# Layer 0 of a DLRM cross tower in high and low parts, with pair products a group ahead

**Profiler page.** How to read it: one execution, slowest core, us unless ns; L and a number is a source line. 1 busy time by engine, 2 the same in 40 slices (tenths; PEclk the granted TensorE clock), 3 DMA queues, 4 the chain that set the end, 5 groups by cost and what they waited for, 6 DMA issues and landing times.

```text
span 671.8 us, 10383 instructions
## 1 busy us (share of the span) xinstructions
PE 652.2 (97%) x2906; PEld 499.1 (74%) x2906; DVE 512.8 (76%) x1330; ACT 460.8 (69%) x1604; POOL 461.5 (69%) x437
## 2 busy tenths in 40 slices
PE   4899999999999999999999999999999999999998
PEld 3576768677797777768688686867779777777877
DVE  4389888889836788888883689888984678888880
ACT  3275869687745777869583595968774577786971
POOL 6788797978754587878783469797865468644540
PEclk9899999999999999999999999999999999999999
DMA  7528824050310321414140040504032032130000
GB/s 188 138 66 236 228 45 138 9 137 11 102 45 3 100 48 48 99 23 124 20 127 7 20 122 8 140 8 137 12 96 52 2 99 49 48 98 0 1 0 1
DMA packets 45967, 47.64 MB, mean 71 GB/s; under 512 B 17686, under 2 KB 30213, under 8 KB 45782
## 3 DMA queue, kind: packets, MB, share of 16 engines
q1 hardware_dynamic: 39279, 43.15, 23.1%
q0 software_dynamic: 5664, 1.38, 2.6%
q10 hardware_dynamic: 967, 2.46, 1.3%
HBM read 40.40 MB, written 5.24 MB: 68 GB/s over the span
## 4 chain that ended last, share of the span: by engine, by line
PE 93%; DMA 3%; SPq 1%; ACT 1%; POOL 1%; DVE 1%; issue 1%; ACTq 0%
PE ring L625 21%; PE ring L626 21%; PE ring L627 21%; PE cur_ps L664 14%; PE aux L683 5%; PE aux L677 5%; PE aux L695 2%; PE aux L643 1%; PE aux L700 1%; DMA eg<-tables,idx 1%; POOL eg L327 1%; PE cur_ps L652 1%; SPq L257 1%; DMA x_by_field<-eg 1%; DMA z<-x_by_field 1%
## 5 line engine op out<-in xcount | busy, mean ns | idle before, releaser
L373 ACT ACTIVATE prod<-ring,xr 128x128 f32<-128x128 f32 x1472 | 413.7, 375 | 128.5 <-PE ring L627 119.1
L522 DVE SCALAR_TENSOR_TENSOR prod<-ring,xr,prod 128x128 f32<-128x128 f32 x1024 | 285.9, 343 | 108.6 <-PE ring L627 87.8
L625 PE MATMUL ring<-w1hi,chi 128*128 128x512 f32 (+1 forms) x640 | 304.5, 476 | 0.9 <-DVE clo L508 0.9
L626 PE MATMUL ring<-w1lo,chi 128*128 128x512 f32 (+1 forms) x640 | 249.6, 390 | 0.0
L627 PE MATMUL ring<-w1hi,clo 128*128 128x512 f32 (+1 forms) x640 | 249.6, 390 | 0.0
L327 POOL DMA_INDIRECT eg<-tables,idx x177 | 191.5, 1082 | 48.9 <-issue 48.1
L625 PEld LDWEIGHTS ring<-w1hi,chi 128*128 128x128 f32 x640 | 120.5, 188 | 49.6 <-issue 22.1
L626 PEld LDWEIGHTS ring<-w1lo,chi 128*128 128x128 f32 x640 | 121.0, 189 | 47.6 <-issue 21.6
L627 PEld LDWEIGHTS ring<-w1hi,clo 128*128 128x128 f32 x640 | 120.3, 188 | 25.9
L336 POOL TENSOR_TENSOR prod<-prod 128x512 f32<-128x512 f32 x64 | 94.5, 1477 | 51.6 <-DVE prod L522 51.5
L339 POOL TENSOR_TENSOR prod<-prod 128x512 f32<-128x512 f32 x64 | 88.2, 1379 | 43.0 <-DVE prod L522 39.2
(11 more groups left out here) (65 smaller groups left out, 238.1 us busy)
## 6 DMA issues: line engine op xcount, KB each, us to landing
z<-x_by_field SPq DMA_DIRECT2D x105, 240.0 KB, 5.2
a<-x_by_field SPq DMA_DIRECT2D x15, 240.0 KB
x_by_field<-eg SPq DMA_DIRECT2D x30, 110.0 KB
eg<-tables,idx POOLq DMA_INDIRECT x177, 2.6
w_sb<-w SPq DMA_DIRECT2D x1, 2496.0 KB, 9.9
xbd<-xr SPq DMA_DIRECT2D x128, 10.0 KB
s_sb<-w ACTq DMA_DIRECT2D x3, 640.0 KB, 10.5
x_by_field<-eg SPq DMA_DIRECT2D x15, 100.0 KB
```

The costliest lines, as they stand in the source:

```text
L373: ins = nc.scalar.activation(prod[:, t % 2, FQ * k + i, :], bank(t, q)[:, i * H:(i + 1) * H], ACT.Copy, scale=xr[:, g % 2, n, f:f + 1])
L522: ins = nc.vector.scalar_tensor_tensor(out=v, in0=bank(t, q)[:, i * H:(i + 1) * H], scalar=xr[:, g % 2, n, f:f + 1], in1=v, op0=ALU.mult, ...
L625: nc.tensor.matmul(o, chi[:, g % 2, c], w1hi[:, w], start=True, stop=False)
L626: nc.tensor.matmul(o, chi[:, g % 2, c], w1lo[:, w], start=False, stop=False)
```

**Old kernel.**

- time, median of 3 runs: 672.98 us
- the profiled execution's own time: 673.57 us
- its span: 671.8 us
- TensorE matmul busy: 652.2 us (97%)
- VectorE busy: 512.8 us (76%)
- GpSimd busy: 461.5 us (69%)
- ScalarE busy: 460.8 us (69%)
- mean DMA rate: 71 GB/s
- ring matmuls, three lines, 640 each: 804 us, summed one by one

**Reference program.**

```python
e = stack([tbl_f[ids[:, f]] for f in range(39)], axis=1)      # (512, 39, 16)
x0 = xk = e
for W in (f0, f1, f2):                                        # rows 39*39, 128*39, 128*39; 128 columns
    z = einsum('bfd,bgd->bfgd', x0, xk).reshape(b, f * g, d)
    xk = einsum('bpd,pm->bmd', z, W)
    outs.append(xk)
z = sum(concatenate(outs, axis=1), axis=-1)                   # (512, 384)
h = concatenate([z, dense_ctx], axis=1)
h = maximum(h @ W_top1 + b_top1, 0)                           # 400 -> 512
h = maximum(h @ W_top2 + b_top2, 0)                           # 512 -> 256
y = h @ W_top3
```

**Change tried.**

- For groups 4 to 15, ScalarE copies the products of pairs `z` to `zhi` in float32r, VectorE subtracts to get `zlo`, and three float32r matmuls per step replace the plain float32 one. The weights of layer 0 are split in the same way, once, in group 0. Groups 0 to 3 keep the plain float32 matmuls.
- `z` and `a3` have one buffer instead of two. From group 2 on, the products of pairs and the copies to `zhi` are made a whole group ahead (for group g+2 during group g); one copy and all four subtractions for g+1 are left in group g.
- The products of layer 1 have three buffers instead of two. The last join of tile t is issued behind the first VectorE turn of tile t+1, and `contract_d` and the copy of its result run two tiles behind.
- The block-diagonal x of group 0 is made by VectorE with a mask, not by eight transfers.
- Other places are retuned, gathers are spread in another way, and several buffers share memory.

```diff
 DVE_Q = [1, 3, 6, 8]
 NR = 6
+NPROD = 3
...
 
 PAIRS = [(0, 1), (1, 3), (3, 5), (5, 7)]
-Z_AFTER = (6, 7, 8, 9)
+
+
+WHOLE = 4
+Z_AFTER = [(9, 10, 11, 12), (6, 7, 8, 9), (0, 1, 2, 4)]
+Z_AHEAD_AFTER = [None, None, (10, 12, 13, 14), (8, 9, 13, 14)]
+ZHI_AHEAD_AFTER, ZHI_AFTER = (18, 20, 23), (None, None, None, 1)
+ZLO_AFTER = (0, 1, 2, 5)
+L0_AT = [(27, 29, 30, 32, 33, 35, 36), (20, 22, 23, 25, 27, 28, 29), (5, 8, 9, 11, 13, 15, 17), (8, 10, 12, 15, 17, 21, 22)]
+CHI_AFTER, CLO_AFTER, SUM_AFTER = [21, 18, 11, 14], [14, 12, 8, 10], [15, 14, 9, 12]
 R_AT, R_OUT_AFTER = 12, 7
-L0_AT = (20, 22, 23, 25, 26, 28, 29)
-CHI_AFTER, CLO_AFTER, SUM_AFTER = 18, 12, 14
-L2_AT, Z2_AFTER = 14, 8
-H1_AT, H1_AFTER = 17, 10
-H2_AT, H2_AFTER = 24, 14
-Y_AT, Y_AFTER = 31, 19
-
-HALF_Z_AFTER = (1, 2, 3, 4)
-HALF_R_AT, HALF_R_OUT_AFTER = 9, 6
-HALF_L0_AT = (8, 10, 11, 12, 13, 14, 15)
-HALF_CHI_AFTER, HALF_CLO_AFTER = 9, 6
-Z_AFTER_0 = (9, 10, 11, 12)
 R_AT_0, R_OUT_AFTER_0 = 23, 14
-L0_AT_0 = (27, 29, 30, 32, 33, 35, 36)
-CHI_AFTER_0, CLO_AFTER_0, SUM_AFTER_0 = 21, 14, 15
...
+S_AT, S_OUT_AFTER = 6, 4
...
+APART_AFTER = (5, 7, 8, 13)
+W0HI_AFTER, W0LO_AFTER = 12, 9
...
-        s_sb = sb("s_sb", [P, 2, F1, P])
-        w1_stage = s_sb[:, :, :, :].rearrange("p a f b -> p (a f b)")[:, 0:NF * H]
-        prod = sb("prod", [P, 2, NSLOT, H])
+        s_sb = sb("s_sb", [P, F1, P])
+        w1_stage = s_sb[:, :, :].rearrange("p f b -> p (f b)")[:, 0:NF * H]
+        prod = sb("prod", [P, NPROD, NSLOT, H])
...
+        own = sb("own", [P, TB])
...
-        a3 = sb("a3", [KP, 2, GC])
-        z = sb("z", [KP, 2, NJ, GC])
+        eg = sb("eg", [KP, 2, slots(0).stop * D])
+        a3 = sb("a3", [KP, GC])
+        z = sb("z", [KP, NJ, GC])
+        zhi = sb("zhi", [KP, NJ, GC], F32R)
+        zlo = sb("zlo", [KP, NJ, GC], F32R)
+        w0hi = sb("w0hi", [KP, NJ * H], F32R)
+        w0lo = sb("w0lo", [KP, NJ * H], F32R)
...
-                if g >= 2:
-                    sp.wait_ge(l0_mm, piece(g - 2, len(pieces(g - 2)) - 1))
-                    sp.wait_ge(aux_mm, AUX["R" if g > 2 else "R half", g - 2] + 1)
+                if g <= WHOLE:
+                    sp.wait_ge(l0_mm, piece(g - 1, len(pieces(g - 1)) - 1))
+                else:
+                    sp.wait_ge(zlo_done, (g - WHOLE) * len(PAIRS))
+                sp.wait_ge(aux_mm, AUX["R", g - 1, len(pieces(g - 1)) - 1] + 1)
                 sp.wait_ge(x_out, g * COPIES * 16)
-                sp.dma_start(a3[:, u, :], x_first(g, 0, GC)).then_inc(a3_in[u], 16)
+                sp.dma_start(a3[:, :], x_first(g, 0, GC)).then_inc(a3_in[u], 16)
                 for c, (lo, hi) in enumerate(PAIRS):
                     for j in range(lo, hi):
-                        sp.dma_start(z[:, u, j, :], x_dram[g, COPIES * j:COPIES * j + KP, :]).then_inc(b_in[u][c], 16)
+                        sp.dma_start(z[:, j, :], x_dram[g, COPIES * j:COPIES * j + KP, :]).then_inc(b_in[u][c], 16)
                 samples_apart(g)
...
+            def zhi_out(g, c):
+                lo, hi = PAIRS[c]
+                act.wait_ge(z_done, (g - 1 + len(FIRST)) * len(PAIRS) + c + 1)
+                if g > WHOLE:
+                    act.wait_ge(l0_mm, piece(g - 1, 0))
+                nc.scalar.activation(zhi[:, lo:hi, :], z[:, lo:hi, :], ACT.Copy).then_inc(zhi_done, 1)
...
-                if t >= 2:
-                    act.wait_ge(cur1_done, t - 1)
+                if t >= NPROD:
+                    act.wait_ge(cur1_done, t - NPROD + 1)
                 for k in range(len(ACT_Q)):
                     multiply(t, k)
                     at = n * len(ACT_Q) + k
...
+                        if at == W0HI_AFTER:
+                            nc.scalar.activation(w0hi[:, :], w0_sb[:, :], ACT.Copy).then_inc(w0hi_done, 1)
...
+                        for c in range(len(PAIRS)):
+                            if g + 1 >= WHOLE and at == ZHI_AFTER[c]:
+                                zhi_out(g + 1, c)
+                            if WHOLE <= g + 2 < NG and c < len(ZHI_AHEAD_AFTER) and at == ZHI_AHEAD_AFTER[c]:
+                                zhi_out(g + 2, c)
+                        if at == phase(g, CHI_AFTER):
                             chi_out(g + 1)
+                    if t >= 2 and k == S_OUT_AFTER:
+                        s_out(t - 2)
...
+            def first_samples_apart(n):
+
+                if n == 0:
+                    dve.wait_ge(const_in, 32)
+                dve.wait_ge(aux_out, AUX["R", 0, next(i for i, (lo, hi) in enumerate(FIRST) if lo <= n < hi)] + 1)
+                nc.vector.tensor_tensor(xbd[:, 0, n, :, :], xr[:, 0, n:n + 1, :].broadcast_to([P, TB, F1]),
+                                        own[:, :].rearrange("p (b o) -> p b o", o=1).broadcast_to([P, TB, F1]),
+                                        ALU.mult).then_inc(first_apart, 1)
...
             def pair_products(g, c):
...
+                nc.vector.tensor_tensor(z[:, lo:hi, :], z[:, lo:hi, :],
+                                        a3[:, :].rearrange("p (o c) -> p o c", o=1).broadcast_to([KP, hi - lo, GC]),
                                         ALU.mult).then_inc(z_done, 1)
+
+            def zlo_out(g, c):
+                lo, hi = PAIRS[c]
+                dve.wait_ge(zhi_done, (g - WHOLE) * len(PAIRS) + c + 1)
+                if g > WHOLE:
+                    dve.wait_ge(l0_mm, piece(g - 1, 0))
+                nc.vector.tensor_tensor(zlo[:, lo:hi, :], z[:, lo:hi, :], zhi[:, lo:hi, :].bitcast(F32),
+                                        ALU.subtract).then_inc(zlo_done, 1)
 
             def clo_out(g, i=0):
                 lo, hi = pieces(g)[i]
...
                 dve.wait_ge(dve_step, t * 2 + 1)
                 dve.wait_ge(act_done, (t + 1) * len(ACT_Q))
                 nc.vector.tensor_tensor(v[:, 12:12 + n, :], v[:, 12:12 + n, :], v[:, 20:20 + n, :], ALU.add).then_inc(dve_step, 1)
+
+            def join_early(t):
+
+                v = prod[:, t % NPROD, :, :]
                 dve.wait_ge(dve_step, t * 2 + 2)
                 dve.wait_ge(pool_step, t * 3 + 2)
                 nc.vector.tensor_tensor(v[:, 0:4, :], v[:, 0:4, :], v[:, 12:16, :], ALU.add).then_inc(joined, 1)
...
+                                    first_products(i, c)
+                            if at == FIRST_CLO_AFTER[i]:
+                                clo_out(0, i)
+                                if i == len(FIRST) - 1:
+                                    sum_cur0(0)
+                        if at == W0LO_AFTER:
+                            dve.wait_ge(w0hi_done, 1)
+                            nc.vector.tensor_tensor(w0lo[:, :], w0_sb[:, :], w0hi[:, :].bitcast(F32),
+                                                    ALU.subtract).then_inc(w0lo_done, 1)
+                        if at in APART_AFTER:
+                            first_samples_apart(APART_AFTER.index(at))
+                    for s in range(max(t - 2, 0), t):
+                        if join_place(s) == (t, k):
+                            join_early(s)
                     if g + 1 < NG:
                         for c in range(len(PAIRS)):
-                            if at == (Z_AFTER if g else Z_AFTER_0)[c]:
+                            if g + 1 < WHOLE and at == Z_AFTER[g][c]:
                                 pair_products(g + 1, c)
-                        if at == (CLO_AFTER if g else CLO_AFTER_0):
+                            if g + 1 >= WHOLE and at == ZLO_AFTER[c]:
+                                zlo_out(g + 1, c)
+                            if WHOLE <= g + 2 < NG and at == phase(g, Z_AHEAD_AFTER)[c]:
+                                pair_products(g + 2, c)
+                        if at == phase(g, CLO_AFTER):
                             clo_out(g + 1)
-                        if at == (SUM_AFTER if g else SUM_AFTER_0):
+                        if at == phase(g, SUM_AFTER):
                             sum_cur0(g + 1)
                 join(t)
+            join_early(NT - 1)
             last_tile_sum()
             for n in range(1, HID1 // P, 2):
...
                     pe.wait_ge(clo_done, piece(g, 0) - 1)
                     pe.wait_ge(summed0, g)
                 c = next(i for i, (lo, hi) in enumerate(PAIRS) if lo <= j < hi)
-                pe.wait_ge(z_done, (g + 1) * len(PAIRS) + c + 1)
-                ins = nc.tensor.matmul(cur0_ps[:, :], w0_sb[:, j * H:(j + 1) * H], z[:, g % 2, j, :],
-                                       start=(j == 0), stop=(j == NJ - 1))
+                w = slice(j * H, (j + 1) * H)
+                if g < WHOLE:
+                    pe.wait_ge(z_done, (g - 1 + len(FIRST)) * len(PAIRS) + c + 1)
+                    ins = nc.tensor.matmul(cur0_ps[:, :], w0_sb[:, w], z[:, j, :], start=(j == 0), stop=(j == NJ - 1))
+                else:
+                    pe.wait_ge(w0lo_done, 1)
+                    pe.wait_ge(zlo_done, (g - WHOLE) * len(PAIRS) + c + 1)
```

(162 more changed lines are left out.)

101 lines of the change are left out of this document (53 added, 48 removed).

**Effect.** The edit cost 9.9% of the run time.

| | before | changed |
|---|---|---|
| time, median | 672.92 us (4 runs) | 739.17 us (4 runs) |
| ratio to before, 95% interval | | 1.0989 [1.0956, 1.1022] |
| span of the profiled execution | 671.8 us | 736.7 us |
| TensorE busy | 652.2 us (97%) | 658.6 us (89%) |
| VectorE busy | 512.8 us | 567.8 us |

The kernel became 10% slower. One of the four runs of before took 2320 us and is left out of the ratio.

What follows compares the result with a forecast made beforehand. TensorE bounds the kernel before; after the change VectorE was to bound nine groups, with zero gain there. Three groups with top layers were to gain 5 us in all, other terms little: 668 us, range 655 to 681.

Steps and rivals of the forecast that it cites:

- The step that failed: Third product buffer and later sums: remove little, as TensorE hardly waits; they let VectorE run with fewer gaps.
- TensorE's saving: Layer 0: three one-pass products take 0.66 us instead of 0.90; seven per group save 1.65 us, twelve groups about 20.
- VectorE as the next bound: Nine groups without top layers: VectorE 36.0 to 37.2 us against TensorE 35.0, so zero gain each, within 0.7 us.
- forecast 4.0 to 5.2: VectorE's subtraction for the low part, over the same tile as the product of pairs: 4.0 to 5.2 us more per group.
- Groups with top layers: Three groups where VectorE is busy only 26 of 45 us: the 1.65 us each arrive, 5 us in all.
- The forecast's best case: Subtraction quicker than the product, VectorE's old waits close, TensorE keeps pace: about 654 us; faster by over 2% 0.23.

Runs made afterwards that it cites:

- the queue mended: Changed kernel with the eight block-diagonal x transfers, and the wait ahead of them, issued behind the next group's store and loads: 685.24 us, ratio to before 1.0194.
- the subtraction cut short: Changed kernel with those transfers behind the loads, plus VectorE's low-part subtraction over 16 of 512 columns from group 5 on: 670.71 us, ratio to before 0.9968.

**Why the prediction was wrong.**

The forecast was 668 us, 655 to 681, most likely within 2%; measured were 739 us.

- **Main cause: a queue, not an engine.** The change makes the products of pairs a whole group ahead, in a single `z` buffer, and runs `contract_d` two tiles behind. SyncE's queue takes its work in order: it waits for `contract_d` of an old tile, issues eight transfers of the block-diagonal x (5.1 us), stores the next x, waits for it to land, and only then loads `z`. VectorE reached the products of pairs first and stood idle 61.7 us in 15 stops, up to 7.7 us each. TensorE's ring filled, TensorE waited 52.7 us for VectorE to empty it, and its granted clock was 0.92 over two such groups. With those eight transfers and the waits ahead of them moved behind the loads of the next group, the kernel took 685.2 us: 54 of the 66 us lost. The idle time ahead of the products was then 0.0 us, so the single buffer alone did not cause it.
- **The step that failed** was that the third product buffer and the later sums "remove little" and only let VectorE run with fewer gaps. The later sums also delay what waits for them on SyncE's queue, and the forecast had no term for when the loads are issued. With the sums one tile behind again and the top layers at their old places the kernel took 713.8 us, with only the store moved ahead of the transfers 713.9 us, in one run each. The same step also missed that VectorE would wait at all: the forecast had VectorE full in the groups without top layers, and over two of them it was 82% busy.
- **TensorE's saving: right, a little too large.** Three float32r matmuls for one plain float32 were to save 1.65 us a group. With the queue mended and the subtraction cut short a group without top layers fell from 36.1 to 34.8 us with TensorE full: 1.3 us. In the chain of such a group of before the seven plain matmuls took 0.89 us each on average (six 0.86, one 1.04) instead of the 0.90 assumed, and in the changed kernel three float32r ones took 0.70 us instead of 0.66; seven times the difference is 1.3. The Trainium skill, "FP8 and Floating Point Precision", section "TensorE Precision Notes", says that true FP32 takes four passes through the array; 0.89 us for a plain layer-0 matmul against 0.23 us for a float32r one agrees.
- **VectorE as the next bound: half right, and hidden behind the queue.** The forecast was 36.0 to 37.2 us of VectorE work in a group without top layers and so no gain there, within 0.7 us. With the queue mended VectorE was busy 73.7 of 75 us in two groups, and the group took 37.4 us, 1.3 us more than before: a loss 0.6 us beyond what the forecast allowed. With the subtraction over 16 of 512 columns it took 34.8 us. The subtraction itself took about 4.7 us a group, inside the forecast 4.0 to 5.2. What the forecast did not have is GpSimd: it was busy 67.4 of the same 75 us and held 55% of the chain of waits there, VectorE 20%. Two of VectorE's additions took 878 and 802 ns where they had taken 710 and 558, and 703 and 558 again with the short subtraction. So the added subtraction filled both engines; which of them would be the limit without the other stays open.
- **Groups with top layers: mis-sized.** The forecast was 1.65 us gained in each of three. The interval fell from 51.0 to 50.5 us: TensorE's busy time in it fell by 1.3 us, but its idle time rose by 0.8 us, as it now waits 0.9 us, ahead of the last top layer, for ScalarE's copy of the result of `contract_d`.
- **First groups: a missing term.** The forecast had none. From group 1 to group 4 the kernel with the mended queue was 10.3 us behind before, some 1.4 us of it a shift of the marker. TensorE was idle 7.3 us between 81 and 200 us, where it had been full, and all of it was waiting for VectorE, which went from 96.4 to 111.0 us busy of 119. Whether the new places, the subtractions or the slower additions weigh most there was not separated.

The forecast's best case, 654 us if the subtraction were cheap, was not reached either: with both obstacles reduced the kernel took 670.7 us, 0.3% under before, since the first groups lose most of what the later ones gain.

**What to carry to other kernels.**

When work is moved ahead, follow its inputs back to the queue that issues them, and list everything that stands in front there, waits first: a transfer that nobody needs yet, but that waits for something late, holds back one that is needed now. Put waits for late events at the back of an in-order queue. And before moving work from a full engine to one at 87%, add it up per stretch, together with what it does to the engine that shares its work: here VectorE and GpSimd both filled up.

**What the runs showed of the hardware.**

- VectorE's and GpSimd's sums of products were slower where both engines were full. Over two groups without top layers, from before to the kernel with the mended queue, two of VectorE's additions with both inputs in SBUF went from 710 to 878 ns and from 558 to 802 ns, and GpSimd's addition of 128x256 from 992 to 1335 ns, for the same shapes; with the subtraction cut short they took 703, 558 and 839 ns. VectorE's fused multiply-add with one input in PSUM stayed at 342, 339 and 341 ns. The Trainium skill, "SBUF — State Buffer", section "Who interferes with whom", says that a VectorE instruction with two SBUF inputs contends with a GpSimd instruction that reads SBUF, and that one with at most one SBUF input, outside the 2-port modes, does not; these rows agree. A third addition of VectorE with two SBUF inputs stayed at 692, 680 and 679 ns, so not every such instruction was slowed. Cutting the subtraction took 6.6 us of subtractions out of two groups, and VectorE's busy time fell by 11.2 us: the subtraction cost more than its own time.
- A transfer of 10 KB costs SyncE's queue 0.60 us to issue. Eight of them held it for 5.1 us, 0.64 us each with the gaps, against 0.46 us each for those of 240 KB to `z` (seven in 3.22 us).
- A stop of TensorE costs more than itself: in two groups of the changed kernel TensorE waited 12.5 us, up to 5.6 us at a time, the granted clock was 0.92, and its busy time was 74.5 us, against 71.3 us for the same work (307 and 308 records) with the mended queue at full clock.
